# Four engine programs in new orders, tasks cut in halves, a loop written out and the constants in two parts

### Which function is being tuned?

```python
# x: 32 sequences x 256 tokens x 128
xn = layernorm(x)
# Mamba-2 branch, 8 heads of 32, state 64
u = layernorm(xn) * gamma + beta
z, xs, B, C, dt = split(u @ W_in + b_in)
dt = softplus(dt + dt_bias); decay = exp(-dt * exp(A_log))
h_t = decay_t * h_(t-1) + (dt_t * xs_t) outer B_t;  y_t = h_t @ C_t       # 256 steps, per head
s = xn + ((y + D_skip * xs) * silu(z)) @ W_out + b_out
# RWKV channel mix
xr = mu_r * xn + (1 - mu_r) * shift(xn);  xk = mu_k * xn + (1 - mu_k) * shift(xn)
g = silu(sigmoid(xr @ W_r.T) * (relu(xk @ W_k.T) ** 2 @ W_v.T))
out = x + s * g
```

### Which lines change?

No operation is added or taken away. On PE, `project_dt`, `apply_masks`, `carry`, `output`, the W_r and the W_v product become two halves each, which are tasks of their own (`do_dtn0`/`do_dtn1`, `do_mA0` to `do_mB1`, `do_off0`/`do_off1`, `do_out0`/`do_out1`, `do_r0`/`do_r1`, `do_v0`/`do_v1`); on ACT the two normalisings, on POOL the dt products. Every engine gets a new order of its tasks, as a cycle: the tasks of block s at its head are followed by tasks of block s+1, so the cycle runs over the edge of a block (`do_b0` to `do_b7` are the spreads, `do_s` and `do_m` the scans and masks, `do_L8` to `do_L0` the log1p polynomial, `do_gout` and `do_resid` the output on DVE, `do_dtexp` the dt exponential, `do_warmE` and `do_warmS` the loads of ACT's tables). The loop is gone: blocks are written out, the first and last ones task by task. Two of the six constant loads get a semaphore of their own, which is waited for later. `do_rows` to `do_v0` and `do_mB0` keep the waits that the same tasks had; ACT's `do_xst0` and DVE's `gate_output` get one wait more each.

```diff
--- before.py
+++ after.py
-        consts_in = sem("consts_in")
+        consts_in, late_in = sem("consts_in"), sem("late_in")
...
+        def stages(s):
+
+            return s + 1 < GROUPS, s < GROUPS, 1 <= s <= GROUPS, s >= 2
+
+        def steps(eng, before, body, after_loop):
+
+            before()
+            for s in range(3, 13):
                 body(s, s % 2)
-            with eng.Fori(1, (GROUPS - 2) // 2) as k:
-                body(k * 2 + 1, 1, True)
-                body(k * 2 + 2, 0, True)
-            for s in range(GROUPS - 1, GROUPS + 2):
-                body(s, s % 2)
+            after_loop()
...
-            sp.dma_start(eye[:, :], identity).then_inc(consts_in, 16)
             sp.dma_start(colc[:, :], cols).then_inc(consts_in, 16)
             sp.dma_start(wraw[:, :], weights).then_inc(consts_in, 16)
+            sp.dma_start(eye[:, :], identity).then_inc(consts_in, 16)
             sp.dma_start(rowc[:, :], rows).then_inc(consts_in, 16)
-            sp.dma_start(triangles[:, :], bf16_consts).then_inc(consts_in, 16)
-            sp.dma_start(sel[:, :], selectors).then_inc(consts_in, 16)
+            sp.dma_start(triangles[:, :], bf16_consts).then_inc(late_in, 16)
+            sp.dma_start(sel[:, :], selectors).then_inc(late_in, 16)
...
-            pe.wait_ge(consts_in, 96)
+            pe.wait_ge(consts_in, 64)
...
+            def output(o, p, part):
+                if part == 0:
+                    output_bias()
+                for t in range(2 * part, 2 * part + 2):
                     for c in range(HALVES):
                         at = W_O + c * D
                         last = mm(misc[:, t * P:(t + 1) * P], yz[:, c, t * P:(t + 1) * P], wraw[:, at:at + D],
                                   start=False, stop=True, skip_group_check=True)
-                last.then_inc(out_ps, 1)
+                if part == 1:
...
+            def do_mB0(s, p):
+                g, pb = s, 1 - p
+                pe.wait_ge(setup_dve, 2)
+                pe.wait_ge(masks_ready, g * 2)
+                apply_masks(pb, 1, 0)
+
+            def do_mB1(s, p):
+                pb = 1 - p
+                apply_masks(pb, 1, 1)
...
+            def do_first(s, p):
+                pe.wait_ge(setup_dve, 3)
+                pe.wait_ge(late_in, 32)
+                project_dt(0, 0)
+                project_dt(0, 1)
+                for c in range(HALVES):
+                    mm(y_ps[c][:, :], sel[:, 0:P], sel[:, 0:TOK], start=True, stop=True)
...
+            def step(s, p):
+                do_xs0(s + 1, 1 - p)
+                do_xs1(s + 1, 1 - p)
+                do_mA0(s, p)
+                do_mA1(s, p)
+                do_mB0(s, p)
+                do_mB1(s, p)
+                do_v1(s, p)
+                do_xsT0(s + 1, 1 - p)
+                do_bc(s + 1, 1 - p)
+                do_b0(s + 1, 1 - p)
+                do_xsT1(s + 1, 1 - p)
+                do_b1(s + 1, 1 - p)
+                do_k(s + 1, 1 - p)
+                do_G(s + 1, 1 - p)
+                do_b2(s + 1, 1 - p)
+                do_out0(s + 1, 1 - p)
+                do_r0(s + 1, 1 - p)
+                do_r1(s + 1, 1 - p)
+                do_out1(s + 1, 1 - p)
+                do_Tu(s + 1, 1 - p)
+                do_b3(s + 1, 1 - p)
+                do_p(s + 1, 1 - p)
+                do_b4(s + 1, 1 - p)
+                do_dtn0(s + 1, 1 - p)
+                do_dtn1(s + 1, 1 - p)
+                do_sums(s + 1, 1 - p)
+                do_b5(s + 1, 1 - p)
+                do_z0(s + 1, 1 - p)
+                do_off0(s + 1, 1 - p)
+                do_Tx(s + 1, 1 - p)
+                do_off1(s + 1, 1 - p)
+                do_b6(s + 1, 1 - p)
+                do_rows(s + 1, 1 - p)
+                do_z1(s + 1, 1 - p)
+                do_b7(s + 1, 1 - p)
+                do_v0(s + 1, 1 - p)
...
+            def do_xst0(s, p):
+                g = s
+                after(act, skip_done, (g - 1) * 2)
+                act.wait_ge(xst_ps, g * 2 + 1)
+                fn(xs_t[p][:, 0, :], front[2][:, :], ACT.Identity, bias=bias_col[:, 4:5]).then_inc(xst_ready, 1)
...
+            def step(s, p):
+                do_xst0(s + 1, 1 - p)
+                do_xst1(s + 1, 1 - p)
+                do_rows(s, p)
+                do_xs0(s + 1, 1 - p)
+                do_bc(s + 1, 1 - p)
+                do_xs1(s + 1, 1 - p)
+                do_gate(s + 1, 1 - p)
+                do_dtxr(s, p)
+                do_warmE(s + 1, 1 - p)
+                do_g0(s + 1, 1 - p)
+                do_krelu(s + 1, 1 - p)
+                do_normu0(s + 1, 1 - p)
+                do_normu1(s + 1, 1 - p)
+                do_g1(s + 1, 1 - p)
+                do_tanh(s + 1, 1 - p)
+                do_expown(s + 1, 1 - p)
+                do_ut(s + 1, 1 - p)
+                do_normx0(s + 1, 1 - p)
+                do_pbc(s + 1, 1 - p)
+                do_kact(s + 1, 1 - p)
+                do_expps(s + 1, 1 - p)
+                do_dtexp(s + 1, 1 - p)
+                do_normx1(s + 1, 1 - p)
+                do_skip0(s + 1, 1 - p)
+                do_xnt(s + 1, 1 - p)
+                do_skip1(s + 1, 1 - p)
+                do_warmS(s + 1, 1 - p)
+                do_z0(s + 1, 1 - p)
+                do_z1(s + 1, 1 - p)
...
+            def step(s, p):
+                do_xc(s + 1, 1 - p)
+                do_yz2(s + 1, 1 - p)
+                do_rstd(s + 1, 1 - p)
+                do_dtx0(s + 1, 1 - p)
+                do_gxn(s + 1, 1 - p)
+                do_dtx1(s + 1, 1 - p)
+                do_resid(s + 1, 1 - p)
+                do_split(s + 1, 1 - p)
+                do_dtxr(s + 1, 1 - p)
+                do_diff(s + 1, 1 - p)
...
+            def step(s, p):
+                do_m2(s, p)
+                do_n0(s + 1, 1 - p)
+                do_gout(s, p)
+                do_s3(s, p)
+                do_n1(s + 1, 1 - p)
+                do_m3(s, p)
+                do_s4(s, p)
+                do_s5(s, p)
+                do_L8(s + 1, 1 - p)
+                do_m4(s, p)
+                do_L7(s + 1, 1 - p)
+                do_n2(s + 1, 1 - p)
+                do_n3(s + 1, 1 - p)
+                do_L6(s + 1, 1 - p)
+                do_m5(s, p)
+                do_soff(s, p)
+                do_L5(s + 1, 1 - p)
+                do_s6(s, p)
+                do_s7(s, p)
+                do_m6(s, p)
+                do_L4(s + 1, 1 - p)
+                do_m7(s, p)
+                do_L3(s + 1, 1 - p)
+                do_gaps(s + 1, 1 - p)
+                do_L2(s + 1, 1 - p)
+                do_mean(s + 1, 1 - p)
+                do_L1(s + 1, 1 - p)
+                do_xr(s + 1, 1 - p)
+                do_L0(s + 1, 1 - p)
+                do_xk(s + 1, 1 - p)
+                do_dtv(s + 1, 1 - p)
+                do_dev(s + 1, 1 - p)
+                do_dta(s + 1, 1 - p)
+                do_yz1_o(s + 1, 1 - p)
+                do_ysum_o(s + 1, 1 - p)
+                do_P0(s + 1, 1 - p)
+                do_rkv(s, p)
+                do_s0(s + 1, 1 - p)
+                do_P1(s + 1, 1 - p)
+                do_var(s + 1, 1 - p)
+                do_P2(s + 1, 1 - p)
+                do_m0(s + 1, 1 - p)
+                do_s1(s + 1, 1 - p)
+                do_s2(s + 1, 1 - p)
+                do_P3(s + 1, 1 - p)
+                do_m1(s + 1, 1 - p)
+                do_resid(s, p)
...
             def gate_output(o, p):
                 dve.wait_ge(out_ps, o + 1)
                 dve.wait_ge(gate_ready, o + 1)
+                after(dve, final_ready, o)
                 v.tensor_tensor(gated_out[:, :], misc[:, :], gate[p][:, :], ALU.mult).then_inc(gated_out_ready, 1)
```

More of the change, by code:

```diff
@@ L272, in project_dt, with dt_bias @@
+            def dt_bias():
                 mm(front[0][:, 32:64], share_b[:, :], row_parts[:, 0:HEADS].unsqueeze(1).to_broadcast([BIAS_ROWS, TILES, HEADS]),
                    start=True, stop=True, skip_group_check=True)
[L274 to L290, removed]
+            def apply_masks(p, c, q):
+                for a, n in ((0, P), (1, C)):
+                    at, to = q * SPAN + a * P, c * 2 * P + q * P + a * C
+                    for h in range(4 * c, 4 * c + 4):
+                        lane = 32 * (h % 4)
+                        for r in range(2):
+                            rows = slice(r * C, (r + 1) * C)
+                            last = mm(y_ps[r][lane:lane + 32, to:to + n], dtx[p][rows, 2 * q + a, h * HEAD_DIM:(h + 1) * HEAD_DIM],
+                                      masks[rows, h, at:at + n], start=False, stop=True, skip_group_check=True)
+                if q == SEQS - 1:
+                    last.then_inc(y_done, 1)
@@ L310, in prefixes, with carry @@
                 last.then_inc(p_ps, 1)
[L312 to L317, removed]
+            def carry(p, c):
+                for q in range(SEQS):
+                    last = mm(misc[:, (c * SEQS + q) * P:(c * SEQS + q + 1) * P], dtx_r[p][:, q, c * P:(c + 1) * P],
```

(367 more changed lines are left out.)

1224 lines of the change are left out of this document (876 added, 348 removed).

### What does the profiler show before the change?

One profiled execution on the slowest core, in us unless ns is written; L12 is line 12 of the kernel. 1 busy time (PEld: TensorE's weight loads), 2 busy tenths in 40 slices (PEclk: granted clock), 3 DMA queues, 4 the chain that ended last, 5 costly groups with the idle time before them and its releaser, 6 DMA issues.

```text
span 376.5 us, 12510 instructions
## 1 busy us (share of the span) xinstructions
PE 319.4 (85%) x4356; PEld 234.2 (62%) x4356; DVE 327.9 (87%) x816; ACT 283.4 (75%) x657; POOL 226.2 (60%) x302
## 2 busy tenths in 40 slices
PE   0969698999898998899998989899998989898544
PEld 0746475757575766757685757667576757567343
DVE  2443989999999999999999999999999999897961
ACT  2566979888887979789788979798888889775400
POOL 4154765758586775757585866757575867644401
PEclk9987999999999999999999999999999999998965
DMA  7550000100000000000000000000000000001010
GB/s 218 168 173 25 0 4 2 30 1 27 7 2 28 0 28 0 28 2 28 0 0 28 0 28 0 28 0 28 0 28 0 0 28 0 28 1 31 2 30 28
DMA packets 17782, 9.95 MB, mean 26 GB/s; under 512 B 736, under 2 KB 17504, under 8 KB 17760
## 3 DMA queue, kind: packets, MB, share of 16 engines
q1 hardware_dynamic: 17760, 9.66, 8.6%
HBM read 5.46 MB, written 4.19 MB: 26 GB/s over the span
## 4 chain that ended last, share of the span: by engine, by line
PE 59%; issue 14%; ACT 11%; DVE 10%; POOL 3%; DMA 1%; SPq 1%; DVEq 1%; POOLq 0%; ACTq 0%
PE y_ps L288 8%; PE misc L336 8%; PE front L326 5%; PE bcast L258 5%; ACT L629 5%; DVE bcast L781 4%; PE front L436 4%; PE front L275 4%; PE front L344 4%; PE misc L315 3%; PE front L268 3%; PE front L428 3%; DVE masks L789 3%; PE front L303 2%; PE front L296 2%
## 5 line engine op out<-in xcount | busy, mean ns | idle before, releaser
L781 DVE TENSOR_TENSOR_SCAN bcast<-bcast,starts 128x384 f32<-128x384 f32 x128 | 118.9, 952 | 2.9 <-PE bcast L258 2.7
L789 DVE TENSOR_TENSOR masks<-bcast,g_all 128x384 f32<-128x384 f32 x128 | 67.1, 545 | 0.1
L664 POOL TENSOR_TENSOR xc<-x_all,mean 128x512 f32<-128x512 f32 x16 | 16.6, 1040 | 63.0 <-DVE q_all L770 63.0
L258 PE MATMUL bcast<-decay_rows,sel 128*128 128x384 bf16 x128 | 39.6, 330 | 11.3 <-DVE masks L789 8.9
L326 PE MATMUL front<-u_t,w_in 128*128 128x256 f32 x128 | 35.2, 402 | 12.2 <-ACT xn_t L529 12.2
L713 POOL TENSOR_TENSOR dtx<-xs,dt 128x256 f32<-128x256 f32 x64 | 37.4, 617 | 5.2 <-DVE dt L807 5.2
L288 PE MATMUL y_ps<-masks,dtx 64*32 64x128 f32 (+1 forms) x2048 | 34.7, 255 | 3.8 <-DVE masks L789 3.8
L670 POOL TENSOR_TENSOR rstd<-variances,minus_half 128x8 f32<-128x8 f32 x16 | 34.4, 2149 | 5.1 <-DVE variances L777 5.0
L258 PEld LDWEIGHTS bcast<-decay_rows,sel 128*128 128x128 bf16 x128 | 13.5, 106 | 38.4 <-DVE masks L789 23.8
L326 PEld LDWEIGHTS front<-u_t,w_in 128*128 128x128 f32 x128 | 22.9, 199 | 19.9 <-ACT xn_t L529 17.8
L261 PE MATMUL front<-u_t,w_in 128*128 128x512 f32 x64 | 34.6, 626 | 0.0
(11 more groups left out here) (132 smaller groups left out, 872.1 us busy)
## 6 DMA issues: line engine op xcount, KB each, us to landing
x_all<-x SPq DMA_DIRECT2D x16, 256.0 KB, 2.7
out<-x_all SPq DMA_DIRECT2D x16, 256.0 KB, 2.2
wraw<-weights SPq DMA_DIRECT2D x1, 644.0 KB, 4.0
sel<-selectors SPq DMA_DIRECT2D x1, 320.0 KB, 4.8
triangles<-bf_consts SPq DMA_DIRECT2D x1, 128.0 KB, 4.1
rowc<-rows SPq DMA_DIRECT2D x1, 76.0 KB, 3.8
eye<-identity SPq DMA_DIRECT2D x1, 64.0 KB, 2.2
colc<-cols SPq DMA_DIRECT2D x1, 6.5 KB, 3.3
```

What stands on the lines that cost most here:

```text
L258: mm(bcast[h % 2][:, 0:WIDE], sel_head[:, h, :], decay_rows[p][:, :], start=True, stop=True).then_inc(bcast_ps, 1)
L781: v.tensor_tensor_scan(bcast[h % 2][:, 0:WIDE], bcast[h % 2][:, 0:WIDE], starts[:, :, :].rearrange("p q i -> p (q i)"), 0.0, ALU.mult, ALU ...
L789: v.tensor_tensor(masks[:, h, :].rearrange("p (q i) -> p q i", q=SEQS), bcast[h % 2][:, 0:WIDE].rearrange("p (q i) -> p q i", q=SEQS), g_a ...
```

### How long did it take before?

| what | before |
|---|---|
| time, median of 3 | 379.57 us (378.89 to 380.4) |
| profiled execution: time, span of the trace | 378.4 us, 376.5 us |
| granted TensorE clock, mean of the span | 0.965 of full speed |
| busy: PE, DVE, ACT, POOL | 319.4, 327.9, 283.4, 226.2 us |
| the chain of work that ended last, by engine | PE 59%, issue 14%, ACT 11%, DVE 10%, POOL 3% |
| DVE idle between 100 and 300 us with a named releaser | 5.4 us, 9 times, all in front of `y_sum`, for PE's `y_ps` |

### What did the forecast say?

DVE's own work, about 20.3 us a block, was taken as the floor, with PE's near 20 us. From 379.6 us, 5.4 us for the blocks and 2 us for the start gave 372.2; predicted 372.5 us, range 366 to 383.

### Faster or slower?

New time over old: 1.0057, so slower.

The changed kernel takes 381.5 us (median of 20 runs, 379.37 to 384.64), the kernel before 379.18 us (377.69 to 380.8). The ratio is 1.0057 with a 95% interval of 1.0032 to 1.0083: slower, by about 0.6%. The profiled execution took 383.45 us, with a span of 381.4 us.

A forecast was written before the change was run, and what follows sets the result against it.

The forecast's parts named there:

- the 20.5 us a block: Middle blocks: PE and DVE almost without slack, 0.37 us less a block for 14 to 15 blocks, -5.4 us.
- The old wait: DVE in front of the sum of y: the new cycle should take away most of it, at most 0.6 us a block.
- The way to the other side: DVE's gating waits for the second output half: 21.3 us a block, 384 us; slower by over 0.5% had chance 0.21.
- DVE's own work, 20.3 us a block, is a floor: Middle blocks: DVE's work, about 0.972 x 20.87 = 20.3 us a block, can't be passed by a new order.
- Writing the loop out shows no price: Loop of middle blocks: writing it out costs nothing, judged by the blocks that were written out before.
- The 2 us at the start: Setup on the start's chain waits for the row constants, not the selectors: some 2 us less, if nothing else takes over.

### Why was the prediction wrong?

Forecast were 372.5 us and faster, and 381.5 us were measured, 0.6% slower. The forecast summed 5.4 us from blocks of 20.5 us in place of 20.87 and 2 us from the start.

**The main cause is the place of one task: on PE the new order puts the second half of the output matmuls behind the W_r matmuls, which wait for ACT's relu of k.** In the changed kernel PE stands 1.0 to 1.2 us a block for that relu, DVE's gating then stands up to 1.5 us for the output half, and ACT 0.4 us for the transposes of u. The order closes a loop of 21.01 us a block. With that half alone moved ahead of the W_r matmuls the block fell to 20.54 us and the kernel to 376.05 us. Moving 0.63 us of ACT's work from in front of the relu to behind it gave 376.72 us. That 20.54 us is the forecast's block is luck: what ended it was ACT's way, not DVE's work, which was 18.7 us there.

**The step that failed is the 20.5 us a block: the old wait taken away, and no new one put in.** The old wait, DVE's in front of the sum of y (0.6 us a block), did go, as argued. But the forecast followed only that wait through the new order and took the two busiest engines' work for the rest; the blocks became 21.01 us, 0.14 us longer in place of 0.37 us shorter. A block is as long as the longest way round from a task to itself in the next block, over all engines. In the changed kernel this goes from the relu through PE's W_r and output halves and the transposes of u, ACT's tasks up to the silu of z, PE's xs projections and masks, back to ACT. ACT idles 3.6 us a block in it, DVE over 1 us. A second way of nearly the same length goes through DVE: from the output half through the gating, scans and `y_off` to PE's W_v half, which stands ahead of the same xs projections and masks. With the first four heads' masks moved ahead of the xs projections, which shortens only the way through ACT, the kernel stayed at 380.49 us and the block at 21.11 us; in the one steady block in which DVE got from its gating to `y_off` in 6.24 in place of 7.30 us, the block was 20.18 us. In the changed kernel such a block still took 21.01 us, so the way through ACT is that long by itself. With both tasks moved the kernel took 359.93 us and the block 19.71 us.

**The way to the other side was named, with the right wait.** The forecast said that DVE's gating might wait for the second output half, at 1 us a block, for blocks of 21.3 us and 384 us. Measured were that wait, blocks of 21.01 us and 381.5 us. The time came out near by two errors against each other: net, the wait cost 0.14 us a block and not 0.43, and the 2 us that this sum takes off for the start didn't come. It had been given too small a chance: the forecast's own count left both engines without slack, and whether ACT's relu of k would be ready in time was nowhere checked.

**"DVE's own work, 20.3 us a block, is a floor" was wrong.** Blocks of 19.71 us have been run, with DVE at work for 18.8 us of them. Busy time of the kernel before held more than work. Small DVE operations there take longer beside POOL: a first step of the polynomial from 178.92 us ends at 179.41 us, POOL's difference, begun before it, at 179.38 us. Four rows of the kernel before between 100 and 300 us (the numbers behind the bar are busy us and mean ns), then the same operations with both tasks moved:

```profile
L802 DVE SCALAR_TENSOR_TENSOR poly<-poly,dt_exp 128x32 f32<-128x32 f32 x79 | 19.4, 245 | 0.0
L822 DVE CAST dt_a_parts<-dt_a 128x32 bf16<-128x32 f32 x10 | 4.5, 451 | 0.0
L799 DVE TENSOR_SCALAR poly<-dt_exp 128x32 f32<-128x32 f32 x9 | 4.5, 497 | 0.0
L813 DVE TENSOR_TENSOR dt_a<-dt,neg_a 128x32 f32<-128x32 f32 x10 | 4.0, 398 | 0.0
```

```profile
L1540 DVE SCALAR_TENSOR_TENSOR poly<-poly,dt_exp 128x32 f32<-128x32 f32 x80 | 17.5, 218 | 0.0
L1551 DVE TENSOR_TENSOR dt_a<-dt,neg_a 128x32 f32<-128x32 f32 x10 | 1.9, 192 | 0.0
L1560 DVE CAST dt_a_parts<-dt_a 128x32 bf16<-128x32 f32 x11 | 1.9, 170 | 0.0
L1537 DVE TENSOR_SCALAR poly<-dt_exp 128x32 f32<-128x32 f32 x10 | 1.7, 171 | 0.0
```

The three that come once a block lose 0.28, 0.33 and 0.21 us, the polynomial's eight steps 0.027 us each: 1.0 of the 1.4 us by which DVE's busy time a block falls (20.2 to 18.8 us).

**"Writing the loop out shows no price" was right, but it missed a gain.** Alone, in the kernel before, writing out takes the block from 20.87 to 20.63 us and the time to 376.44 us, 2.4 us less. The trace of the kernel before had it: its one full block ahead of the loop takes 20.62 us. So against the old order written out, the new orders and the constants cost 381.5 - 376.4 = 5.1 us; 13 blocks at 21.01 - 20.63 = 0.38 us are 4.9 us of it. With the output half alone moved, at 376.05 us, the new orders are worth no more than the old order written out; only both moves together gain. These are medians: the two profiled executions lie 2 us above and 2 us below theirs.

**The 2 us at the start were mis-sized.** The forecast let setup start when the row constants land and counted the lead to the end. (The two loads behind them move 448 KB in the trace, not the 0.38 MB that the forecast gives; its sum doesn't use that.) Setup did start 1.3 us earlier, at 7.21 us. In the kernel before, the constants' split alone measured 378.31 us against 378.84, a ratio of 0.9979 (0.9955 to 1.0003). The lead of 1.4 us reached the table load at 29.56 us and was gone at the second silu of z (34.12 us against 34.17), where the granted clock of TensorE was lower (0.84 against 0.97 between 32 and 42 us); that the clock is the cause wasn't tested. In the changed kernel it was gone sooner: the input of POOL's next normalising now stands behind the two mixes on DVE, and POOL starts it at 20.83 us, against 20.73 before. Between 42 and 52 us the granted clock of the changed kernel is 0.70, against 1.00 before. All that lies outside the 13 middle blocks, fill and drain together, takes 106.65 us in the profiled execution of the changed kernel and 105.54 us in that of the kernel before: 1.1 us more, where 2 us less were forecast.

### What carries over to other kernels?

When in-order engines are laid out anew, no engine's busy time tells the length of a block: follow each task round, over all engines, to itself in the next block, and ask of each task that waits who else stands behind it in its queue. A task whose inputs are ready should not stand behind one that waits for another engine: moving one 0.9 us task gave 5.4 us here. Where two such ways round are about equally long, a fix of one measures as nothing, and says nothing against it until the other is cut too.

### What did the runs show of the hardware?

**Small DVE operations stretch while POOL works.** In the changed kernel, the timelines of two blocks (start us, length us, work), DVE and then POOL:

```profile
159.20 0.17 DVE L1540 SCALAR_TENSOR_TENSOR poly<-poly,dt_exp 128x32 f32<-128x32 f32 x1
...
159.69 0.27 DVE L1540 SCALAR_TENSOR_TENSOR poly<-poly,dt_exp 128x32 f32<-128x32 f32 x1
...
180.20 0.61 DVE L1540 SCALAR_TENSOR_TENSOR poly<-poly,dt_exp 128x32 f32<-128x32 f32 x1
...
181.13 0.90 DVE L1540 SCALAR_TENSOR_TENSOR poly<-poly,dt_exp 128x32 f32<-128x32 f32 x1
...
183.02 0.53 DVE L1540 SCALAR_TENSOR_TENSOR poly<-poly,dt_exp 128x32 f32<-128x32 f32 x1
```

```profile
159.30 1.18 POOL L1396 TENSOR_TENSOR dtx_r<-dtx,decays 64x256 f32<-64x256 f32 x2
...
180.15 1.18 POOL L1396 TENSOR_TENSOR dtx_r<-dtx,decays 64x256 f32<-64x256 f32 x2
181.30 1.20 POOL L1396 TENSOR_TENSOR dtx_second<-dtx,decays 64x256 f32<-64x256 f32 x2
182.47 1.03 POOL L1319 TENSOR_TENSOR diff<-xn_t 128x512 f32<-128x512 f32 x1
```

The operation takes 0.17 us at its shortest. At 159.20 us it starts 0.10 us ahead of POOL's `dtx_r` and isn't held; at 180.20 us it starts 0.05 us behind it and takes 0.61 us. The last one shown ends at 183.55 us, POOL's difference at 183.50. The two stretched steps from 180.20 and 181.13 us add 1.07 us to DVE's way from the gating to `y_off` (7.30 against 6.24 us), and they do so in every steady block but that at 159 us. The scans and masks, which read PSUM, don't stretch (means of 948 and 544 ns against 952 and 545 before). The Trainium skill, page "SBUF — State Buffer", section "SBUF: two separate sides", says that VectorE and GpSimd share one pair of ports as an exclusive lock held for a whole instruction, and that a VectorE operation with two SBUF inputs needs it against a GpSimd operation that reads SBUF. These rows agree.

**Written out, the loop is faster, evenly.** The kernel before runs 12,510 instructions in its profile, written out 11,732, and nearly every block loses 0.23 us, not one of two. The Trainium skill, page "Runtime: NRT & Kernel Launch", section "Instruction fetch mechanics", says that a taken branch can force a fetch and that kernels prefer full unrolling. The measured direction agrees; a stall at the branch would show in one block of two, and by the starts of the silu of z none does. Between 100 and 300 us DVE is busy for 193.85 us in the loop and 193.77 us written out, and waits 5.4 us in front of the sum of y in both. So the shorter block shows as less busy time of DVE (20.2 and 20.0 us a block) and not as less waiting; the copy of dt_a, one of the operations that stretch, falls from 0.45 to 0.30 us, while the first step of the polynomial rises from 0.50 to 0.62. What in the loop shifts them is not settled.

**Single blocks are 0.85 us longer in the changed kernel**, two of 13 in the profiled execution. Each holds a wait of PE of about 0.6 us (0.65 and 0.57) inside the masks, for nothing that the profile shows; with the output half moved the longest block, 21.40 us, holds one of 0.60. Its runs spread over 5.3 us, those of the kernel before over 3.1. The cause stays open.
